# A two-layer graph network: tests of the tiles' first nodes on GpSimd, the first feature part rounded by chunk, the first subtraction earlier, weights loaded by SyncE

**Trace summary.** The page is one execution under the profiler, slowest core; times in us unless marked ns, Lnnn a source line. Parts: engine busy times, 40 slices in busy tenths (PEclk is TensorE's granted clock), DMA queues, the critical chain, the costliest instruction groups (busy, mean ns, idle before and its releaser), DMA issues.

```text
span 698.4 us, 13925 instructions
## 1 busy us (share of the span) xinstructions
PE 588.9 (84%) x5005; PEld 491.6 (70%) x5005; DVE 458.1 (66%) x1241; ACT 399.2 (57%) x754; POOL 509.4 (73%) x528
## 2 busy tenths in 40 slices
PE   0039989788888869999999999989898899998864
PEld 0029878687787756778788888877776777777654
DVE  6777878777877758975666675665555655465224
ACT  3458858687767631466576585474555555555113
POOL 9387777777777777777777777777777777777740
PEclk9999999999988989999999999998999999999875
DMA  6511113121315225223232223232322222222212
GB/s 147 109 31 41 41 41 68 41 68 41 68 41 121 40 50 111 53 66 74 66 82 65 71 72 82 67 74 60 73 67 66 65 67 67 66 65 66 56 28 70
DMA packets 42278, 46.22 MB, mean 66 GB/s; under 512 B 26791, under 2 KB 30047, under 8 KB 42203
## 3 DMA queue, kind: packets, MB, share of 16 engines
q0 software_dynamic: 16192, 24.90, 18.3%
q1 hardware_dynamic: 20681, 12.54, 7.0%
q10 hardware_dynamic: 5329, 7.81, 3.3%
HBM read 40.69 MB, written 4.51 MB: 65 GB/s over the span
## 4 chain that ended last, share of the span: by engine, by line
POOL 28%; PE 19%; issue 10%; DVE 3%; ACT 2%; DMA 1%; DVEq 0%; POOLq 0%
POOL rows L586 28%; PE psum L1471 7%; PE psum L1424 4%; PE psum L1404 3%; PE psum L1488 2%; ACT pull_distance L1283 1%; DMA pulled_src<-pulled_sources 1%; PE psum L1445 1%; PE psum L1456 1%; DVE shared L825 1%; PE psum L1700 1%; DVE message L764 0%; DMA rows<-feature_table,src_idx 0%; PE psum L1548 0%; ACT message L1268 0%
## 5 line engine op out<-in xcount | busy, mean ns | idle before, releaser
L586 POOL DMA_INDIRECT rows<-feature_table,src_idx x318 | 308.8, 971 | 97.5 <-issue 96.0
L1471 PE MATMUL psum<-h_parts,shared 125*128 125x288 bf16 x1650 | 215.5, 290 | 1.3 <-DVE message L792 1.3
L1471 PEld LDWEIGHTS psum<-h_parts,shared 125*128 125x128 f16 x1650 | 163.9, 100 | 47.9 <-issue 4.7
L523 POOL DMA_INDIRECT rows<-feature_table,src_idx x156 | 152.1, 975 | 56.3 <-issue 55.4
L1268 ACT ACTIVATE message<-message 128x384 f32<-128x384 f32 x96 | 49.2, 520 | 124.8 <-DVE message L764 113.5
L1630 PE MATMUL psum<-h_parts_space,shared 125*120 125x291 bf16 x650 | 109.8, 302 | 0.0
L1283 ACT ACTIVATE pull_distance<-centred_src,constants_sb 125x384 f16<-125x384 f16 (+1 forms) x192 | 96.9, 575 | 20.8 <-DVE centred_src L807 20.1
L825 DVE TENSOR_SCALAR shared<-centred_src,constants_sb 125x384 f16<-125x384 f16 (+2 forms) x432 | 106.9, 322 | 1.3 <-PE psum L1471 0.3
L764 DVE TENSOR_TENSOR message<-rows,psum 128x384 f32<-128x384 f32 x96 | 42.3, 481 | 80.6 <-DMA rows<-feature_table,src_idx 70.5
L1617 PE MATMUL psum<-shared 128*128 128x300 f16 x260 | 59.9, 315 | 41.2 <-ACT shared L1169 21.1
L1630 PEld LDWEIGHTS psum<-h_parts_space,shared 125*120 125x120 f16 x650 | 89.3, 142 | 6.1
(11 more groups left out here) (124 smaller groups left out, 561.7 us busy)
## 6 DMA issues: line engine op xcount, KB each, us to landing
rows<-feature_table,src_idx POOLq DMA_INDIRECT x474, 2.5
edges<-edge_attr SPq DMA_DIRECT2D x104, 64.0 KB
pulled_src<-pulled_sources ACTq DMA_DIRECT2D x24, 187.5 KB
x_sb<-early_sources ACTq DMA_DIRECT2D x4, 500.0 KB
feature_table<-h SPq DMA_DIRECT2D x6, 210.0 KB
x_sb<-x SPq DMA_DIRECT2D x3, 210.0 KB
early_table<-h SPq DMA_DIRECT2D x3, 210.0 KB
out<-x_mid SPq DMA_DIRECT2D x3, 210.0 KB
```

The source lines that it names most:

```text
L523: nc.gpsimd.indirect_dma_start(out=rows[:, u % SLOTS, j, 0:FEAT], out_offset=None, in_=tables[0], in_offset=bass.IndirectOffsetOnAxis(ap=s ...
L586: nc.gpsimd.indirect_dma_start(out=rows[:, slot, j, 0:FEAT], out_offset=None, in_=table, in_offset=bass.IndirectOffsetOnAxis(ap=index[:, t ...
L1471: last = nc.tensor.matmul(psum[:, bank, 0:3 * FEAT], pull_onehot[set_of(group) % 2][:, b, tile * TILE:(tile + 1) * TILE], h1_parts[:, b].r ...
```

**Timings so far.**

| what | value |
|---|---|
| time, median of 3 runs (lowest to highest) | 703.79 us (703.16 to 704.17) |
| the profiled execution: its own time, its span | 700.3 us, 698.4 us |
| granted TensorE clock, mean | 0.941 |
| TensorE matmul busy, share of the span | 588.9 us, 84% |
| VectorE busy | 458.1 us, 66% |
| ScalarE busy | 399.2 us, 57% |
| GpSimd busy | 509.4 us, 73% |
| GpSimd's gathers of the second layer from its table (L586) | 318, 308.8 us busy, 971 ns each |
| GpSimd's gathers of the first layer (L523) | 156, 152.1 us busy, 975 ns each |

**Task.**

```python
def L0(x, edge_index, W, B):                 # first layer
    src, dst = edge_index
    agg = segment_sum(x[src], dst)
    deg = maximum(segment_sum(ones, dst), 1) # cut: where(deg == 0, 1, deg)
    return agg / deg[:, None] @ W.T + x @ B.T

def L1(x, edge_index, edge_attr, We, be, W1, b1, W2, b2, gamma, beta):   # second layer
    src, dst = edge_index
    msg = relu(x[src] + edge_attr @ We + be)
    h = x + segment_sum(msg, dst)
    h = relu(h @ W1 + b1) @ W2 + b2
    h = (h - mean(h)) * rsqrt(var(h) + 1e-5) * gamma + beta
    return relu(h)

h = maximum(layernorm(x), 0)
x = x + L0(h, edge_index, W, B)
h = maximum(layernorm(x), 0)
x = x + L1(h, edge_index, edge_attr, We, be, W1, b1, W2, b2, gamma, beta)
```

**Patch.** GpSimd copies the first nodes of the tiles to integers and makes the columns of tests from a row that ScalarE copied out of PSUM; VectorE only reduces them to the flag. ScalarE rounds the first bf16 part of each chunk of h inside the loop that normalises the chunks, one chunk behind. The first subtraction (`split_features(0)`) stands on VectorE right behind the flag, ahead of the edges' keys; before, it stood behind the first one-hots. The second rounding keeps its place, the third comes after the counts of the first period. The 12 loads of weights are issued by SyncE behind the loads of x; before, ScalarE issued them behind the normalisation.

```diff
--- before.py
+++ after.py
@@ -258,6 +258,7 @@
         tile_min = sb("tile_min", [QUADS, 4])
         tile_max = sb("tile_max", [QUADS, 4])
         starts_diag = sb("starts_diag", [QUADS, N_TILES + 4])
+        starts_row = sb("starts_row", [1, N_TILES + 4])
         starts_i = sb("starts_i", [1, N_TILES], i32)
         checks = sb("checks", [1, N_TILES - 1 + N_GROUPS + 3 * PERIODS + 4])
         odd_f = sb("odd_f", [1, 1])
@@ -397,6 +398,8 @@
         self_added = sem("self_added")
         diag_ready = sem("diag_ready")
         starts_done = sem("starts_done")
+        starts_copied = sem("starts_copied")
+        checks_made = sem("checks_made")
         routing_ready = sem("routing_ready")
 
         onehot_ready = [sem(f"onehot_ready{layer}") for layer in range(2)]
@@ -456,6 +459,14 @@
                 for p0, p1 in PART_SPANS:
                     sp.dma_start(x_sb[p0:p1, chunk_blocks(c)],
                                  node_major(x)[p0:p1, chunk_blocks(c)]).then_inc(x_loaded[c], 16)
+            edge_weights = [(w_edge_sb[row:row + EDGE_FEAT], w_edge) for row in EDGE_ROWS] + [
+                (w_edge_sb[row + EDGE_FEAT:row + EDGE_FEAT + 1], b_edge) for row in EDGE_ROWS]
+            for dst_ap, src_ap in ((w_self_sb[:], w_self), *edge_weights, (w1_sb[:], w1), (w2_sb[:], w2),
+                                   (b1_col, b1), (b2_col, b2), (gamma_col, gamma), (beta_col, beta)):
+                sp.dma_start(dst_ap, src_ap).then_inc(weights_loaded, 16)
+
+            sp.wait_ge(consts_made, 1)
+            sp.dma_start(w_neigh_sb[0:FEAT, 0:FEAT], w_neigh).then_inc(weights_loaded, 16)
             for layer in range(2):
 
                 for c in range(N_CHUNKS):
@@ -543,6 +554,35 @@
             chain(nc.gpsimd.memset(dst_f[:, LAST_TILE:], -1e6), 8)
             chain(nc.gpsimd.tensor_copy(dst_f[0:LAST_ROWS, LAST_TILE:], dst_i[0:LAST_ROWS, LAST_TILE:]), 9)
             nc.gpsimd.tensor_tensor(key[:], block_of[:], dst_f[:], ALU.add).then_inc(sources_ready, 1)
+
+
+            pool.wait_ge(starts_copied, 1)
+            chain(nc.gpsimd.tensor_copy(starts_i[:], starts_row[:, 0:N_TILES]), 10)
+            n_checks = [0]
+
+            def check_columns(n):
+                n_checks[0] += n
+                return checks[0:1, n_checks[0] - n:n_checks[0]]
+
+            def check_reach(first, tiles, stride, window, n):
+
+                count = N_TILES // stride
+                last = first + tiles - 1
+                made = check_columns(count)
+                chain(nc.gpsimd.tensor_tensor(
+                    made, starts_row[:, last:last + (count - 1) * stride + 1:stride],
+                    starts_row[:, first:first + (count - 1) * stride + 1:stride], ALU.subtract), n)
+                chain(nc.gpsimd.tensor_scalar(made, made, -float(window - TILE_WINDOW), None, ALU.add), n + 1)
+
+            chain(nc.gpsimd.tensor_tensor(check_columns(N_TILES - 1), starts_row[:, 0:N_TILES - 1],
+                                          starts_row[:, 1:N_TILES], ALU.subtract), 11)
+            check_reach(0, TILES_PER_GROUP, TILES_PER_GROUP, WINDOW, 12)
+            check_reach(0, UNIT, PERIOD, UNIT_WINDOW, 14)
+            check_reach(UNIT, GATHERED, PERIOD, GATHERED_WINDOW, 16)
+            chain(nc.gpsimd.tensor_tensor(check_columns(PERIODS), needed_starts[0:1],
+                                          starts_row[:, 0:(PERIODS - 1) * PERIOD + 1:PERIOD], ALU.subtract), 18)
+            nc.gpsimd.tensor_copy(check_columns(4), starts_row[:, N_TILES:]).then_inc(checks_made, 1)
+            assert n_checks[0] == checks.shape[1]
 
             nc.gpsimd.tensor_scalar(early_row[:], src_f[:, 0:EARLY * TILES_PER_GROUP], float(EARLY_NODES), None,
                                     ALU.min).then_inc(early_ready, 1)
@@ -668,38 +708,18 @@
 
             nc.vector.tensor_copy(numbers_ps, numbers_f)
 
-
-
-            dve.wait_ge(starts_done, 1)
-            chained(nc.vector.tensor_copy(starts_i[:], starts_ps[0:1]))
-            n_checks = [0]
-
-            def check_columns(n):
-                n_checks[0] += n
-                return checks[0:1, n_checks[0] - n:n_checks[0]]
-
-            def check_reach(first, tiles, stride, window):
-
-                count = N_TILES // stride
-                last = first + tiles - 1
-                nc.vector.scalar_tensor_tensor(
-                    check_columns(count), starts_ps[0:1, last:last + (count - 1) * stride + 1:stride],
-                    -float(window - TILE_WINDOW), starts_i[0:1, first:first + (count - 1) * stride + 1:stride],
-                    ALU.add, ALU.subtract)
-
-            nc.vector.tensor_tensor(check_columns(N_TILES - 1), starts_ps[0:1, 0:N_TILES - 1],
-                                    starts_i[0:1, 1:N_TILES], ALU.subtract)
-            check_reach(0, TILES_PER_GROUP, TILES_PER_GROUP, WINDOW)
-            check_reach(0, UNIT, PERIOD, UNIT_WINDOW)
-            check_reach(UNIT, GATHERED, PERIOD, GATHERED_WINDOW)
-            nc.vector.tensor_tensor(check_columns(PERIODS), needed_starts[0:1],
-                                    starts_ps[0:1, 0:(PERIODS - 1) * PERIOD + 1:PERIOD], ALU.subtract)
-            chained(nc.vector.tensor_copy(check_columns(4), wide_ps))
-            assert n_checks[0] == checks.shape[1]
+            dve.wait_ge(checks_made, 1)
             chained(nc.vector.tensor_reduce(odd_f[:], checks[:], AX, ALU.max))
             chained(nc.vector.tensor_scalar(odd_i[:], odd_f[:], 0.0, None, ALU.is_gt))
             nc.vector.drain().then_inc(routing_ready, 1)
 
+            def split_features(i):
+
+                dve.wait_ge(part_made, N_CHUNKS + i)
+                nc.vector.tensor_tensor(h_rest[:], (h, h_rest)[i][:], h_parts[:, :, i, 0:FEAT],
+                                        ALU.subtract).then_inc(rest_made, 1)
+
+            split_features(0)
             dve.wait_ge(sources_ready, 1)
             chained(nc.vector.tensor_tensor(key[:], key[:], starts_ps, ALU.subtract))
 
@@ -840,12 +860,6 @@
                 height = (ROW, FEAT)[layer]
                 window = sums[layer][0:height, bass.ds(start, made.shape[-1])]
                 return nc.vector.tensor_tensor(window, window, made[0:height], ALU.add)
-
-            def split_features(i):
-
-                dve.wait_ge(part_made, i + 1)
-                nc.vector.tensor_tensor(h_rest[:], (h, h_rest)[i][:], h_parts[:, :, i, 0:FEAT],
-                                        ALU.subtract).then_inc(rest_made, 1)
 
             def gathered_onehot(u):
 
@@ -998,9 +1012,7 @@
                 if c == 0:
 
                     dve.wait_ge(table_written[0], 32 * N_CHUNKS)
-                    if not general:
-
-                        dve.wait_ge(part_made, 3)
+                    dve.wait_ge(part_made, N_CHUNKS if general else N_CHUNKS + 2)
                 dve.wait_ge(transposed[0], 2 * (c + 1))
                 normalise(x_mid, c, 1)
 
@@ -1053,7 +1065,6 @@
                     for half in range(2):
                         unit_onehots(0, half)
                     gathered_onehot(0)
-                    split_features(0)
                     split_features(1)
                     for u in range(PERIODS):
                         period_step(u)
@@ -1126,17 +1137,23 @@
             act.wait_ge(eps_made, 1)
 
             nc.scalar.activation(first_root[:], eps_col[0:1], ACT.Sqrt)
+            def first_part(c):
+
+                here = chunk_blocks(c)
+                act.wait_ge(h_dve, c + 1)
+                act.wait_ge(h_act, c + 1)
+                nc.scalar.copy(h_parts[:, here, 0, 0:FEAT], h[:, here]).then_inc(part_made, 1)
+
+            act.wait_ge(consts_made, 1)
             for c in range(N_CHUNKS):
                 deviations(0, c)
                 normalise(x_sb, 0, c)
-            edge_weights = [(w_edge_sb[row:row + EDGE_FEAT], w_edge) for row in EDGE_ROWS] + [
-                (w_edge_sb[row + EDGE_FEAT:row + EDGE_FEAT + 1], b_edge) for row in EDGE_ROWS]
-            for dst_ap, src_ap in ((w_self_sb[:], w_self), *edge_weights, (w1_sb[:], w1), (w2_sb[:], w2),
-                                   (b1_col, b1), (b2_col, b2), (gamma_col, gamma), (beta_col, beta)):
-                act.dma_start(dst_ap, src_ap).then_inc(weights_loaded, 16)
-
-            act.wait_ge(consts_made, 1)
-            act.dma_start(w_neigh_sb[0:FEAT, 0:FEAT], w_neigh).then_inc(weights_loaded, 16)
+                if c == 2:
+                    act.wait_ge(starts_done, 1)
+                    nc.scalar.copy(starts_row[:], psum[0:1, 0, 0:N_TILES + 4]).then_inc(starts_copied, 1)
+                if c > 0:
+                    first_part(c - 1)
+            first_part(N_CHUNKS - 1)
             act.wait_ge(constants_loaded, 16)
 
             def lo_distances(u, j):
@@ -1156,9 +1173,8 @@
 
             def round_part(i):
 
-                if i > 0:
-                    act.wait_ge(rest_made, i)
```

(12 more changed lines are left out.)

**Estimate beforehand.** The prediction took GpSimd's stream of gathers as the bound and summed start +1.6, subtraction -1.9 and waits on messages -0.6 to -0.9 us from 703.79 us: 702.9 us, 8 in 10 between 701.0 and 705.0.

**Effect.** The kernel needs nearly the same time, 0.36% less.

| what | before | after |
|---|---|---|
| median of 20 runs each (lowest to highest), us | 703.33 (700.12 to 706.51) | 700.67 (697.74 to 702.75) |
| ratio to before, 95% interval | | 0.9964 (0.9951 to 0.9978) |
| profiled execution: time, span, us | 700.3, 698.4 | 697.74, 695.9 |
| granted TensorE clock, mean | 0.941 | 0.948 |

The change makes the kernel faster by 0.36%, 2.5 us (1.5 to 3.4 by the interval). Part of the distance is the reference: the forecast was counted from 703.79 us, and the kernel before took 703.33 in these runs.

The account below looks back on a forecast made before the run.

Parts of the forecast that it names:

- What bounds the kernel: GpSimd's gather stream from 27.97 us on; gains on ScalarE, VectorE or TensorE count only through the first gather's start or shorter gathers.
- The start: First gather, needing the table of h and the routing flag: taken to come 1.6 us later.
- the mean of the two: First gather's delay: table about 2.5 us later, flag about 0.8; which gates was not shown, so 1.6 was taken.
- The strongest other way: Table gates the start, 2.5 us later; moved subtraction holds the first gather 2.65 us; about 706 us, no separate chance given.
- The subtraction: VectorE's first subtraction, which held a gather 3.14 us against a mean of 0.98, moved ahead: 1.9 us won back.
- The head start of the other engines: First layer: VectorE, ScalarE and TensorE some 5 us ahead, taking perhaps 0.6 us off GpSimd's waits on messages.
- The sum: Whole kernel: +1.6 - 1.9 - 0.6 = -0.9 us, a small gain within 0.2%.

**Why the prediction was wrong: the bound held, the start was misjudged, and the sum was too small.**

**What bounds the kernel.** The prediction said that GpSimd's stream of 506 gathers sets the end, and that gains elsewhere reach it only through the gathers' start or length. The first half is borne out: the last gather starts 2.46 us earlier in the trace and the span ends 2.5 us earlier. The second half was too strong, as the prediction's own 0.6 us for waits on messages allows. With four operations of 2.65 us added to VectorE that hold no gather, the kernel lost 1.1%, 7.8 us, and GpSimd waited 4.47 us for TensorE and 2.90 us for VectorE's messages. TensorE's chain has little to spare.

**The start, predicted 1.6 us later: it was 0.84, and this step failed.** The work put into ScalarE's loop delayed h by 2.5 us and the flag by 0.7, both as predicted. The step that failed is the mean of the two that was taken for the first gather. The gather waits for whichever comes later, and before the change the table had landed 1.5 us before GpSimd was through with the flag (at 25.14 us, against 26.69). So of the table's delay of 2.35 us, 1.5 cost nothing. The flag's 0.72 moved the gather in full, and the table, landing at 27.49 us with the change, added 0.12 on top: 0.84. With the tests put back on VectorE the flag came 0.9 us later than in the changed kernel, the last write of the table was issued 0.9 us earlier, and the first gather came 0.77 us later: there the flag gates again. The strongest other way in the prediction, a gather 2.5 us later behind the table, needed a table without that slack. In the five kernels that start as the changed one does the first gather varied between 28.30 and 29.13 us, so 0.84 is good to some 0.5 us.

**The subtraction, predicted 1.9 us: it was 1.9, and this is the main cause of the gain.** Its 2.65 us on VectorE held a gather for 3.14 us instead of 0.94. Made ahead of the stream, it only stretched the first gather from 1.16 to 1.47 us, so 1.9 us are won; the strongest other way had it held for the whole 2.65. The second subtraction still holds a gather, for 3.15 us instead of 3.38, which wins another 0.2. At the tenth gather the stream is 1.28 us ahead although it started 0.84 us later, 2.12 us by length. With this subtraction alone put back behind the first one-hots the tenth gather came 2.55 us later and the kernel took 701.86 us, 2.8 us (0.9 to 4.7) more than the changed kernel by the two ratios to the kernel before. That is the whole of the measured gain within the interval: without this part the ratio is 1.0004. TensorE's last scatter of the first layer was 3.9 us later there as well, but GpSimd waited for no other engine longer than the ordinary 0.3 us.

The page "SBUF — State Buffer" of the Trainium skill (section "Who interferes with whom") says that a VectorE instruction with two inputs in SBUF contends with a GpSimd instruction that reads SBUF. The traces agree: the operation with two SBUF inputs held every gather that started within it (four such operations held gathers for 2.32 to 3.34 us), and one of the same 2.65 us with an input from PSUM left gathers at 0.94 us. A gather reads its row numbers from SBUF. The operation with the PSUM input was a comparison with repeated inputs, so that the place of the input alone makes the difference is likely and not shown.

**The head start of the other engines, predicted 0.6 us.** In the traces it is 0.64 us at one gather in the second layer: 0.94 us of waiting for messages before, 0.30 after, as TensorE starts the first layer's last scatter at 241.27 instead of 247.60 us. In the three traces with a longer wait at this gather (before the change, with four operations on PSUM added, with the third rounding put back) the gather starts 64.0 to 64.6 us after that scatter. By an estimate from these, TensorE's chain is some 4 us early there after the change (241.27 + 64.3 = 305.6 us, and the gather starts at 309.92). With the third rounding, ScalarE's, put back ahead of the first counts the scatter came at 245.96 us and that wait was 1.99 us, but the kernel's time didn't differ (700.08 us, ratio 0.9967 with an interval from 0.9947 to 0.9988, beside 0.9964). So its worth is not settled.

**The sum.** The three terms as the two traces show them are 0.84 - 2.12 - 0.64 = -1.9 us, where the prediction had -0.9: the oversized start is most of that difference. The other 0.5 us of the trace comes from the lengths of later gathers, and is chance as far as these runs show: between the tenth and the last gather the difference of the two traces goes from -1.28 to +0.44, to -2.88 and to -2.46 us, as single gathers are held in one execution and not in the other. What the medians gained beyond the tenth gather's 1.28 us (2.5 in all, 1.5 to 3.4) is open. Moving the weights alone put the tenth gather 1.25 us ahead, as far as the whole change did: 0.38 us by an earlier start, the rest because the subtraction met the gathers at another moment. The ratio was 0.9981 (0.9960 to 1.0002), 1.3 us, so whether it does anything by itself is open too.

**What to carry to other kernels.**

When one engine issues without a pause to the end, compare its instructions one by one between two traces: the start and every stretched instruction are terms of the sum, and the others matter only where a wait of that engine names them. Ahead of a stream of GpSimd's indirect DMAs is the place for VectorE's long operations with two SBUF inputs; within the stream each one of 2.65 us cost 1.3 to 2.4 us here, ahead of it 0.3. Where a start waits for two things, it follows the later one: read from the trace before how early the other one was, and let a delay count only beyond that, rather than taking a mean of both.

**What the runs showed of the hardware that was not expected.**

- How much one subtraction on VectorE costs the stream depends on its phase. The gather under way keeps its 0.94 us; the first one that starts within the operation ends some 0.8 us after the operation does (with the weights alone moved, at 37.56 us after an end at 36.75; with four subtractions added, at 56.43 after 55.61). The stream's first gather, which takes 1.16 us undisturbed, ended 1.05 us after the moved subtraction (at 30.28 after 29.23). The four added operations of 2.65 us held gathers for 3.34, 2.34, 3.12 and 2.32 us.
- VectorE's short one-hot operations can hold one gather through several of them when they stand back to back, as in the kernel before, where eight of them took 1.90 us. Here the gather was already under way when they started:

```profile
348.18 2.50 POOL L586 DMA_INDIRECT rows<-feature_table,src_idx  x1 [0.30 <-issue]
348.67 1.90 DVE L825 TENSOR_SCALAR shared<-centred_src,constants_sb 125x384 f16<-125x384 f16 x8
```

- Summed over 506 gathers, the time beyond 0.944 us each was between 10.4 and 15.7 us in the traces without added operations (13.6 before, 10.9 after). Single executions of one kernel lay 3.5 to 8 us apart in time; that such holds are the reason is likely and was not tried.
